# Row normalisation for the local layers, inside full attention instead of in a block behind it

### What does this kernel compute?

```python
x = x + selective_scan(_layernorm(x))
x = x + experts(_layernorm(x))
x = x + full_attention(_layernorm(x))      # 16 heads of 8 channels over 256 rows
x = x + local_layers(_layernorm(x))        # 6 layers; the x on the left is added at the very end

def _layernorm(x, eps=1e-05):
    m, v = mean(x, axis=-1), var(x, axis=-1)
    return (x - m) / sqrt(v + eps)
```

### What does the change do?

normalise_all is gone. full_attention takes the store as an argument. A sequence's rows are stored by SyncE behind the copies of the sequence four ahead; VectorE takes the moments and aggregates them at steps 5 and 7 four turns behind the scores, GpSimd forms the reciprocal roots, and VectorE normalises the rows in X at step 13 six turns behind. Statistics have a place for each of the 32 tiles. The last sequences are done behind the loop.

```diff
+                def keep(b):
+                    sp.wait_ge(x_ready, b + 1)
+                    need(sp, stored, 16 * b)
+                    at = slice(b * TPS, b * TPS + TPS)
+                    sp.dma_start(store[:, at, :], X[:, at, :]).then_inc(stored, 16)
+
-                for b in range(SEQS):
-                    stack(b)
+                for b in range(SEQS + 4):
+                    if b < SEQS:
+                        stack(b)
+                    if b >= 4:
+                        keep(b - 4)
...
-                for b in range(SEQS):
-                    parts(b)
+                def inverse(b):
+                    pool.wait_ge(var_ready, b + 1)
+                    at = slice(b * TPS, b * TPS + TPS)
+                    nc.gpsimd.tensor_tensor(scale[:, at], var[:, at], root[:, :], ALU.pow).then_inc(scale_ready, 1)
...
+                for b in range(SEQS + 7):
+                    if b < SEQS:
+                        parts(b)
+                    if b >= 7:
+                        inverse(b - 7)
...
+                def moments(b):
+                    dve.wait_ge(x_ready, b + 1)
+                    for t in range(TPS):
+                        nc.vector.bn_stats(stats[:, b * TPS + t, :], X[:, b * TPS + t, :]).then_inc(bn_done, 1)
+
+                def spread(b):
+                    dve.wait_ge(bn_done, TPS * (b + 1))
+                    for t in range(b * TPS, b * TPS + TPS):
+                        nc.vector.bn_aggr(mv[:, t, :], stats[:, t, :]).then_inc(aggr_done, 1)
+                    dve.wait_ge(aggr_done, TPS * (b + 1))
+                    nc.vector.tensor_scalar(var[:, b * TPS:b * TPS + TPS], mv[:, b * TPS:b * TPS + TPS, 1], EPS, None, ALU.add).then_inc(var_ready, 1)
+
+                def norm_rows(b):
+                    dve.wait_ge(scale_ready, b + 1)
+                    dve.wait_ge(stored, 16 * (b + 1))
+                    for t in range(TPS):
+                        at = b * TPS + t
+                        ins = nc.vector.tensor_scalar(X[:, at, :], X[:, at, :], mv[:, at, 0:1], scale[:, at:at + 1],
+                                                      ALU.subtract, ALU.mult)
+                    ins.then_inc(x_normed, 1)
...
-                dve.wait_ge(x_ready, SEQS)
+                        if b >= 4 and h == 5:
+                            moments(b - 4)
+                        if b >= 4 and h == 7:
+                            spread(b - 4)
+                        if b >= 6 and h == 13:
+                            norm_rows(b - 6)
+                for b in range(SEQS - 4, SEQS):
+                    if b >= SEQS - 2:
+                        moments(b)
+                        spread(b)
+                    norm_rows(b)
+                dve.wait_ge(x_normed, SEQS)
...
-        normalise_all(nc, X, store)
```

More of the change, by code:

```diff
@@ L911, in expert_layer, with full_attention @@
         sem.clear()
-def full_attention(nc, X, ident, w_q, b_q, w_k, b_k, w_v, b_v, w_o, b_o, table):
+def full_attention(nc, X, ident, w_q, b_q, w_k, b_k, w_v, b_v, w_o, b_o, table, store):
     H, D = 16, 8
@@ L952, in full_attention @@
         rden, on, oT = sb("rden", [P, TPS, HALF]), sb("on", [P, TPS, H, D]), sb("oT", [P, SEQ])
+        stats, mv = sb("rowstats", [P, TILES, 6]), sb("mv", [P, TILES, 2])
+        var, scale, root = sb("rowvar", [P, TILES]), sb("scale", [P, TILES]), sb("root", [P, TPS])
         ps_x, ps_q, ps_o, ps_w = ps("ps_x"), ps("ps_q"), ps("ps_o"), ps("ps_w")
@@ L965, in full_attention @@
         out_made, out_added, x_ready = sem("out_made"), sem("out_added"), sem("x_ready")
+        stored, halves_set, bn_done, aggr_done = sem("stored"), sem("halves_set"), sem("row_bn"), sem("row_aggr")
+        var_ready, scale_ready, x_normed = sem("row_var"), sem("row_scale"), sem("x_normed")
         LOADS = 16 * 10
@@ L1032, in parts @@
                     nc.gpsimd.tensor_tensor(QK[s][:, 2, :], f, QK[s][:, 1, :], ALU.subtract).then_inc(split, 1)
-                for b in range(SEQS):
-                    parts(b)
+                def inverse(b):
+                    pool.wait_ge(var_ready, b + 1)
+                    at = slice(b * TPS, b * TPS + TPS)
+                    nc.gpsimd.tensor_tensor(scale[:, at], var[:, at], root[:, :], ALU.pow).then_inc(scale_ready, 1)
+                nc.gpsimd.memset(root[:, :], -0.5).then_inc(halves_set, 1)
+                pool.wait_ge(halves_set, 1)
+                for b in range(SEQS + 7):
[3 more added lines that the diff above has]
+                        inverse(b - 7)
             @block.vector
@@ L2286, in local_layers @@
         sem.clear()
[L2289 to L2311, removed]
 def add_and_store(nc, X, store, out):
@@ L2353, in mamba_moe_attention_local @@
         full_attention(nc, X, ident, a["w_q"], a["b_q"], a["w_k"], a["b_k"], a["w_v"], a["b_v"], a["w_o"], a["b_o"],
-                       a["table"])
-        normalise_all(nc, X, store)
+                       a["table"], store)
         local_layers(nc, X, ident, a["w_qkv"], a["q_scale"], a["k_scale"], a["l_wo"], a["ln_g"], a["ln_b"],
```

### What does the profiler show before the change?

The page is one execution under the profiler, slowest core; times in us unless marked ns, Lnnn a source line. Parts: engine busy times, 40 slices in busy tenths (PEclk is TensorE's granted clock), DMA queues, the critical chain, the costliest instruction groups (busy, mean ns, idle before and its releaser), DMA issues. The chain is left out here.

```text
span 4861.8 us, 122904 instructions
## 1 busy us (share of the span) xinstructions
PE 4430.7 (91%) x46344; PEld 3197.1 (66%) x46344; DVE 3621.5 (74%) x6997; ACT 3301.7 (68%) x6248; POOL 3572.1 (73%) x2862
## 2 busy tenths in 40 slices
PE   6888766799389999999999999999999999999996
PEld 4666454677157776777767776777767777677774
DVE  4999845566477877877777877777777778778774
ACT  5777522466167777777777777777777777777774
POOL 1777602211489898899889898898988998898982
PEclk8999978899699999999999999999999999999998
DMA  1000000332111111111111111111111111111111
GB/s 28 14 16 14 16 1 13 58 57 47 57 39 32 39 31 45 48 31 32 38 45 41 40 32 37 46 40 39 32 44 38 42 32 40 44 32 40 31 36 49
DMA packets 184909, 174.62 MB, mean 36 GB/s; under 512 B 127244, under 2 KB 167445, under 8 KB 173464
## 3 DMA queue, kind: packets, MB, share of 16 engines
q1 hardware_dynamic: 181272, 166.56, 14.4%
q10 hardware_dynamic: 3072, 0.40, 0.1%
HBM read 23.91 MB, written 4.22 MB: 6 GB/s over the span
## 5 line engine op out<-in xcount | busy, mean ns | idle before, releaser
L1738 PE MATMUL l_ps_w<-l_Wqkv,l_sT 128*128 128x512 f32 x2304 | 1203.5, 611 | 43.4 <-DVE l_t L2077 40.5
L2228 POOL TENSOR_TENSOR l_qk<-l_qk,l_t 128x512 f32<-128x512 f32 x768 | 973.1, 1272 | 345.3 <-DVE l_t L2077 345.3
L2239 POOL TENSOR_TENSOR l_rn<-l_n,l_half 128x16 f32<-128x16 f32 x384 | 1159.2, 3019 | 32.0
L2248 POOL TENSOR_TENSOR l_qk<-l_qk,l_rn 128x512 f32<-128x512 f32 x768 | 816.0, 1072 | 21.3
L1927 ACT ACTIVATE l_sq<-l_ps_w 128x512 f32<-128x512 f32 x768 | 460.7, 600 | 426.7 <-PE l_ps_w L1738 424.3
L2062 DVE TENSOR_REDUCE l_n<-l_sq 128x8 f32<-128x512 f32 x768 | 504.1, 677 | 22.3 <-ACT l_sq L1927 22.1
L2075 DVE TENSOR_TENSOR l_qk<-l_ps_w,l_ownq 128x512 f32<-128x512 f32 x384 | 263.4, 686 | 343.3 <-ACT l_sq L1927 342.9
L1748 PE MATMUL l_ps_t<-ident,l_qk 128*128 128x128 f32 x3072 | 478.1, 278 | 33.9 <-POOL l_qk L2248 16.3
L1738 PEld LDWEIGHTS l_ps_w<-l_Wqkv,l_sT 128*128 128x128 f32 x2304 | 379.3, 192 | 186.3 <-DVE l_t L2077 67.8
L1748 PEld LDWEIGHTS l_ps_t<-ident,l_qk 128*128 128x128 f32 x3072 | 345.0, 141 | 223.6 <-issue 118.4
L1764 PEld LDWEIGHTS l_ps_s<-l_kT,l_qz 128*64 128x64 f32 x12288 | 425.1, 139 | 29.8 <-issue 1.2
(11 more groups left out here) (289 smaller groups left out, 10091.4 us busy)
## 6 DMA issues: line engine op xcount, KB each, us to landing
l_Vs<-l_V SPq DMA_DIRECT2D x96, 768.0 KB, 5.3
l_Vs<-l_V SPq DMA_DIRECT2D x96, 128.0 KB, 5.3
l_Wqkv<-in_w_qkv_dram SPq DMA_DIRECT2D x12, 768.0 KB, 4.7
m_stack<-m_T SPq DMA_DIRECT2D x192, 32.0 KB, 1.9
a_qs<-a_qs SPq DMA_DIRECT2D x96, 64.0 KB
a_ks<-a_ks SPq DMA_DIRECT2D x32, 192.0 KB
l_xs<-X SPq DMA_DIRECT2D x96, 64.0 KB
l_xf<-X SPq DMA_DIRECT2D x96, 64.0 KB
```

The costliest lines, as they stand in the source:

```text
L1738: nc.tensor.matmul(ps_w[j % 2][:, :], sT[:, t * P:t * P + P], Wqkv[:, c * CH:c * CH + CH], start=True, stop=True).then_inc(qkv_made, 1)
L2228: nc.gpsimd.tensor_tensor(qk[:, 4 * t + c, :], qk[:, 4 * t + c, :], t2[c % 2][:, :], ALU.add).then_inc(roped, 1)
L2239: nc.gpsimd.tensor_tensor(rn[:, t, heads], n2[:, t, heads], half[:, :], ALU.pow).then_inc(powed, 1)
L2248: nc.gpsimd.tensor_tensor(v, v, rn[:, t, HC * c:HC * c + HC].unsqueeze(2).to_broadcast([P, HC, D]), ALU.mult).then_inc(scaled, 1)
```

### How long did it take before?

| What | Before |
| --- | --- |
| Time, median of 3 (lowest to highest) | 4862.38 us (4859.19 to 4862.38) |
| Profiled execution: own time, span | 4863.69 us, 4861.8 us |
| Busy over the span: TensorE, VectorE, ScalarE, GpSimd | 91%, 74%, 68%, 73% |
| Attention, 1030 to 1110 us: TensorE, VectorE, GpSimd busy | 78.21, 55.28, 13.21 us of 80 |
| 1228 to 1265 us: TensorE, VectorE, GpSimd busy | 0.00, 18.36, 8.82 us of 37 |

### What happened to the run time?

The kernel now needs 0.55% less time.

| What | Before | After |
| --- | --- | --- |
| Time, median of 5 (lowest to highest) | 4859.42 us (4857.22 to 4862.38) | 4832.33 us (4830.69 to 4838.65) |
| Profiled execution: own time, span | 4863.69 us, 4861.8 us | 4830.69 us, 4828.9 us |
| End of attention's last addition to first instruction of the local layers | 34.47 us | 7.31 us |
| First to last addition of attention's output | 298.89 us | 298.85 us |

The ratio of the times is 0.9945, with a 95% interval of 0.9931 to 0.996: faster by 27.1 us, inside the forecast range.

What follows compares the result with a forecast made beforehand. The prediction took the normalising block between attention and the local layers, 34.5 us with TensorE idle, as wholly on the path. 4862 us less 26 us, plus 2 us of loop cost, gave about 4838.5 us, between 4831 and 4849 us.

Steps and rivals of the forecast that it cites:

- the forecast range: Whole-kernel time between 4831 and 4849 us, with chance 0.93 of being faster by over 0.2%.
- The block goes, a tail of about 8.7 us stays: Behind attention's last addition: about 7.5 us of VectorE's remaining work plus some 1.2 us of barrier; about 26 of 34.5 us go.
- The added VectorE work costs 0 to 0.4 us a turn, about 2 us in all: Inside attention's turns: about 1.7 us of VectorE work each, mostly in waits for scores; loss over twelve to fourteen turns.
- The stores delay nothing: In attention's loop: stores go out behind the copies that the next turn needs, so they should cost no time.
- The strongest way to the other side: Added VectorE work holds up scores 1.7 us in 14 turns, giving back 24 us: about 4861 us; within 0.2%, chance 0.05.
- The sum, 4838.5 us: Whole kernel: 4862 us, less 26 us for the block behind attention, plus 2 us for the loop.
- the loop's price: In attention's turns: about 2 us in all lost to the added VectorE work.
- the figure that the sum set out from: Time of the kernel before, entered in the forecast sum as 4862 us.

### Why was the prediction right?

The time fell by 27.1 us (4859.42 to 4832.33 us) because the block behind attention, which stood wholly on the path, became a tail of 7.3 us: from the end of attention's last addition to the first instruction of the local layers the trace has 34.47 us before and 7.31 us after, 27.2 us less. Four other runs tie time to that stretch, each time set against the kernel before as measured beside it:

| Kernel | Stretch | Stretch less than before | Time less than before |
| --- | --- | --- | --- |
| Added loop work, old block kept | 33.3 us | 1.1 us | -0.1 us |
| All normalising behind attention, stores inside | 21.3 us | 13.1 us | 14.7 us |
| As changed, run again | 7.3 us | 27.2 us | 26.0 us |
| Stores only, nothing normalised | 2.9 us | 31.5 us | 31.9 us |

- **The block goes, a tail of about 8.7 us stays.** Right; 7.31 us were measured. The terms were each a little long: a pair of moments 0.48 us for 0.58 us, a pair of aggregations 0.25 us for 0.34 us, and each of the last two sequences 2.3 us for 2.9 us, mostly by shorter hand-overs between the engines.
- **The added VectorE work costs 0 to 0.4 us a turn, about 2 us in all.** The mechanism was right, the size too large: it costs nothing. Most turns take 20.92 to 20.95 us before and after with 1.46 us more VectorE work in each (0.47 + 0.24 + 0.17 + 0.58), and the added work alone, with the old block kept, changed the time by 0.1 us. Even 2.8 us more of it in each turn lengthened the turn by only 0.10 us. VectorE waits for scores, and between 930 and 1190 us TensorE waited for no maximum in any of these kernels. That the second score bank is what lets a maximum come late is the kernel's order read, not tested by a kernel with one bank.
- **The stores delay nothing.** Right: no VectorE or TensorE instruction waits for one, and the turns stay as they were, although SyncE itself waited 8.5 us in all for stores before it. Before, the store took the 7.0 us from 1244.72 to 1251.73 us with all engines waiting. The Trainium skill, on the page "DMA: Bandwidth & Descriptors" in the section "Rules for kernel authors", advises to issue a transfer early and to wait for it late; the trace agrees, as that wait of 7.0 us became none.
- **The strongest way to the other side**, added work that holds up the scores in full and gives back 24 us, did not happen, for the reason above.
- **The sum, 4838.5 us, lay 6.2 us above 4832.33 us.** About 1.4 us is the tail, 2 us the loop's price that was not there, and 3 us the figure that the sum set out from: 4862.38 us, where the kernel before measured 4859.42 us beside the changed one.

What the prediction did not separate is that the gain has two sources. With every piece of the normalising put behind attention, and only the stores left inside, the kernel already took 4845.61 us, 14.7 us below the kernel before: the powers then run beneath other work, the scores hide the store with its 7.0 us, and the engines meet once instead of three times. Placing the arithmetic among the scores as well brings the other 13.3 us.

The profiled spans differ by more, 32.9 us, and the 5.1 us of it that lie in attention's first two turns cannot be credited to the change: two executions of one and the same kernel, that with the loop's work done three times, differed there by 5.65 us, about half by longer waits of TensorE and half by the granted clock, 1.00 in one and 0.64 in the other between 900 and 905 us. With the changed kernel run again, its first two turns took 51.9 us, and yet the time was 26.0 us less than before, not over 30 us.

### What carries over to other kernels?

A stage that one engine works through while the others wait can be worth nearly its whole length: with nothing normalised at all, 31.5 of 34.5 us went here. Before the work is spread into a loop, it pays to count what the stage loses to order and to exposed transfers, since here half of the gain came with all the arithmetic still behind the loop. Work for an engine that waits for another's results can be free if it falls into those waits: read that from the idle time before each instruction and confirm it by the period of the loop, not by busy shares. Compare stretch by stretch before crediting a change with the difference of two profiled spans.

### What did the runs show of the hardware that was not expected?

The start of attention, from its first maximum to its first addition, took 51.9 us in one execution and 57.55 us in another of the same kernel. About 2.7 us of the difference are waits, 0.9 us of it for an earlier copy; for the rest, ScalarE took 3.63 us instead of 2.03 us to issue two small copies, and its exponentials, which TensorE waits for, stood behind them. All three traces with a start of over 57 us have 3.6 to 3.7 us for this issue, the four with a start below 53 us 1.9 to 2.3 us. The other 2.9 us are the granted clock: TensorE was busy for 2.60 us from 895 to 900 us, and the clock averaged 0.68 there and 0.64 in the next 5 us, against 1.00 in the other execution, that is, mostly 1.2 GHz against 2.4 GHz.

The clock's first rise differs too. Up to 878.8 us TensorE's instructions begin at the same times in the two traces, to 0.01 us, but the three matmuls at 879.23 us took 0.33 us in one and those at 879.28 us 0.53 us in the other, which had the short ones from 880.18 us. The Trainium skill, on the page "TensorE: Matmul & The Clock Gate" in the section "What's actually happening", names just these two levels and says that the monitor behind the clock gate runs free, so that the point of a change depends on where the first matmul falls. The traces agree in so far as the same instructions met different clocks; what the monitor did they do not show.
